# A layer of feed-forward, attention and feed-forward on one core: a group's head projections placed between the feed-forward products of the next group

## The chip, the core and the metric

The kernel runs on one core of one Trainium2 chip. The metric is device microseconds of one execution. In what follows PE is TensorE, PEld its weight loads, DVE is VectorE, ACT is ScalarE, POOL is GpSimd and SP the engine that issues most DMAs.

## What is computed

Input x is 2 x 1024 tokens of 512 floats. Three blocks follow one another, each with a residual:

```
x = x + 0.5 * ffn(layernorm(x))
x = x + attention(layernorm(x))
x = x + 0.5 * ffn(layernorm(x))

ffn(n):       gate = n @ gate_w.T + low-rank term;  up likewise
              (silu(gate) * up) @ down_w.T + low-rank term       (512 -> 1376 -> 512)
attention(n): q = n @ Wq.T (32 heads of 16), k = n @ Wk.T, v = n @ Wv.T (8 heads of 16)
              q and k rotated by position:  q * cos + half_turned(q) * sin
              causal softmax(q k^T / 4) v,  then @ Wo.T
```

## The kernel before

The program is five blocks in a row: `ffn` (the first feed-forward), `projections`, `attention`, `output_projection`, `ffn` again. Each block has its own SBUF tensors, its own streams for the five engines, and ends when all of them have ended. The order on every engine is written out by hand; each engine runs its stream in order and waits on semaphores.

Tokens are worked on in 4 groups of 512 (NGROUP, index t), each of 4 tiles of 128 (TILES, index j). To keep float precision each factor is cut into a high and a low float32r part, and each product is three matmuls (PRODUCTS): high x high, low x high, high x low.

**`ffn`.** A group has 11 chunks (FC, index c) of 128 hidden columns, the last of 96. A chunk is 12 gate matmuls (bank 4), 12 up matmuls (bank 5) and then the 12 down matmuls of the chunk before it (banks 0 to 3, which gather the group's output y). Between PE's steps ACT takes tanh of the gate (L587), DVE makes the two products into `ffn_hid` (L637, L642), ACT casts its high part (L593) and POOL subtracts its low part (L493). A chunk has three places numbered `at` = 3c, 3c+1, 3c+2: before gate, between gate and up, between up and down. At these places the function `turn` puts other work: in group 0 the merging of the low-rank terms into the weights (class WeightMerge, "jobs"), and the layer norm and transposes of the next group's x (class Norm: statistics L335, L342, deviation on POOL L351 and L353, scaling L361, transposes L368 into banks 6 and 7, high part L380, low part L384). The residual (L630) of group t-1 stands on DVE after chunk 0 of group t; SP then stores the new x tiles to DRAM (L460).

**`projections`.** Starts when the first `ffn` has ended. SP loads Wq, Wk, Wv, the first 512 tokens of the new x, and cos and sin in 16 pieces (L727 to L733). PE transposes the weights (L664); ACT and DVE cut them (L670, L675). Then for each group: layer norm and transposes as above, under the name `attn_x`; the product for v (12 matmuls, L788), copied by ACT (L810) and transposed back by PE (L796); four products for q and one for k. Each of these five "steps" goes: DVE half-turns it (stream_shuffle L866), POOL multiplies by sin (L768), DVE multiplies the product by cos (L871), POOL adds (L772), ACT casts a bf16 part (L822), DVE subtracts it (L848), ACT casts the next part (L824), DVE subtracts the last (L852), SP stores three parts (L743). The products go round a ring of four PSUM banks. The next group's statistics, transposes and cuts stand at fixed steps of the group before.

**`attention`** begins with SP's loads of q and k parts (L993) after `projections` has ended.

## Time and profile before

| | us |
|---|---|
| median of 3 runs | 1606.21 (1605.19 to 1606.73) |
| the profiled execution | 1601.44 |
| its span in the trace | 1599.4 |
| PE busy | 1408.8 (88%) |
| DVE, ACT, POOL busy | 762.9, 534.1, 280.0 |

A row of the trace has a start in us from the span's beginning, a duration, the engine, the line in kernel.py, the operation with its tiles, and in brackets how long the engine was idle before it and what ended that. A matmul's duration contains its way through the array; how fast matmuls follow one another is read from their starts. "PEclk" is the clock granted to PE, 1.00 being 2.4 GHz and 0.50 being 1.2 GHz.

### The profile page before, as it was taken

To read this page: it belongs to the slowest core of one execution; us is meant where nothing else is said; L and a number is where in the kernel's file an instruction comes from. 1 tells how busy PE (TensorE), PEld (TensorE's weight loads), DVE (VectorE), ACT (ScalarE), POOL (GpSimd) and SP (SyncE) were. 2 spreads that over 40 slices of the span, in tenths; PEclk is the share of its full clock that TensorE was granted. 3 is DMA by queue.
4 is the path that set the end of the run, shared out by engine and by line. 5 is a ranking of instruction groups with operands and counts; after the bars stand their busy time and mean duration, and the time that the engine had idled before them with its cause. 6 is when DMAs were issued, how large, how long until landed. Compare 5 with 4: busy or idle time off the path is not lost. (4 is left out here: it accounts for less than half of the span.)

```text
span 1599.4 us, 19571 instructions
## 1 busy us (share of the span) xinstructions
PE 1408.8 (88%) x7017; PEld 893.0 (56%) x7017; DVE 762.9 (48%) x1953; ACT 534.1 (33%) x1005; POOL 280.0 (18%) x305
## 2 busy tenths in 40 slices
PE   4999999999766547899999999996666999999999
PEld 3787878878555431222222222221554878878787
DVE  5433222221166668788888888860342223232212
ACT  4222121111122220667767767775111111111111
POOL 1111111111124460111111111111000111111111
PEclk9999999999977775899999999998777999999999
DMA  5210102010233352242332322402962002020100
GB/s 180 71 50 31 49 0 80 1 53 1 73 78 86 83 124 31 36 61 36 50 54 37 57 46 36 66 12 61 231 163 86 1 1 79 1 79 1 53 0 27
DMA packets 95376, 90.57 MB, mean 57 GB/s; under 512 B 50496, under 2 KB 58688, under 8 KB 95280
## 3 DMA queue, kind: packets, MB, share of 16 engines
q1 hardware_dynamic: 91840, 88.97, 23.1%
q8 instruction: 55, 0.90, 0.2%
q10 hardware_dynamic: 3440, 0.36, 0.2%
q14 instruction: 41, 0.34, 0.1%
HBM read 62.82 MB, written 25.95 MB: 56 GB/s over the span
## 5 line engine op out<-in xcount | busy, mean ns | idle before, releaser
L1149 ACT ACTIVATE probs<-psum 128x512 f32<-128x512 f32 (+1 forms) x608 | 313.9, 579 | 134.3 <-PE psum L1085 131.8
L1070 PE MATMUL psum<-k_stack,q_stack 96*128 96x512 bf16 (+3 forms) x768 | 253.6, 349 | 50.1 <-DMA k_stack<-k_parts 28.6
L1175 DVE CUSTOM_DVE_ANT_0 masked_scores<-psum,mask 128x128 bf16<-128x128 f32 (+3 forms) x512 | 234.5, 484 | 37.1 <-PE psum L1070 30.8
L637 DVE SCALAR_TENSOR_TENSOR ffn_hid<-ffn_hid,psum 128x512 f32<-128x512 f32 (+1 forms) x88 | 60.5, 688 | 360.9 <-ACT ffn_hid L587 360.9
L493 POOL TENSOR_TENSOR ffn_hidL<-ffn_hid,ffn_hidH 128x512 fp32r<-128x512 f32 (+1 forms) x88 | 114.1, 1297 | 645.1 <-ACT ffn_hidH L593 645.1
L1085 PE MATMUL psum<-q_stack,k_stack 98*128 98x512 bf16 (+1 forms) x608 | 221.6, 373 | 5.8 <-DMA q_stack<-rowmax_T 3.1
L1070 PEld LDWEIGHTS psum<-k_stack,q_stack 96*128 96x128 bf16 x768 | 74.8, 98 | 245.8 <-DVE rowmax L1175 126.4
L1172 DVE TENSOR_REDUCE rowmax<-psum 128x1 f32<-128x512 f32 x256 | 176.1, 688 | 41.6 <-PE psum L1070 41.5
L1101 PE MATMUL psum<-probs,v_ones 128*32 128x512 f32 (+3 forms) x1536 | 163.4, 498 | 0.3 <-POOL probs L1057 0.3
L587 ACT ACTIVATE ffn_hid<-psum 128x512 f32<-128x512 f32 (+1 forms) x88 | 52.7, 599 | 332.1 <-PE psum L551 332.1
L1057 POOL TENSOR_SCALAR_AFFINE_SELECT probs<-probs 128x512 f32<-128x512 f32 x128 | 81.5, 637 | 425.4 <-ACT probs L1149 425.4
L551 PE MATMUL psum<-ffn_xT_high,gateH 128*128 128x512 f32 (+1 forms) x352 | 142.5, 405 | 2.9 <-DVE gateL L283 1.5
L551 PE MATMUL psum<-ffn_xT_high,upH 128*128 128x512 f32 (+1 forms) x352 | 141.1, 401 | 1.4 <-DVE upL L283 1.4
L551 PE MATMUL psum<-ffn_xT_low,gateH 128*128 128x512 f32 (+1 forms) x352 | 140.2, 398 | 0.0
L593 ACT CAST ffn_hidH<-ffn_hid 128x512 fp32r<-128x512 f32 (+1 forms) x88 | 54.7, 621 | 256.1 <-DVE ffn_hid L642 256.1
L551 PE MATMUL psum<-ffn_xT_high,gateL 128*128 128x512 f32 (+1 forms) x352 | 140.1, 398 | 0.0
L529 PE MATMUL psum<-downH,ffn_hidH 128*128 128x512 f32 (+1 forms) x352 | 140.0, 398 | 0.0
L529 PE MATMUL psum<-downL,ffn_hidH 128*128 128x512 f32 (+1 forms) x352 | 139.2, 396 | 0.0
L551 PE MATMUL psum<-ffn_xT_low,upH 128*128 128x512 f32 (+1 forms) x352 | 139.2, 395 | 0.0
L529 PE MATMUL psum<-downH,ffn_hidL 128*128 128x512 f32 (+1 forms) x352 | 138.8, 394 | 0.0
L551 PE MATMUL psum<-ffn_xT_high,upL 128*128 128x512 f32 (+1 forms) x352 | 138.2, 393 | 0.0
L642 DVE TENSOR_TENSOR ffn_hid<-ffn_hid,psum 128x512 f32<-128x512 f32 (+1 forms) x88 | 60.5, 687 | 117.5 <-PE psum L551 117.5
(115 smaller groups left out, 1673.4 us busy)
## 6 DMA issues: line engine op xcount, KB each, us to landing
q_stack<-q_parts SPq DMA_DIRECT2D x96, 128.0 KB, 4.4
q_parts<-parts SPq DMA_DIRECT2D x48, 128.0 KB, 1.8
ffn_x<-L_attn_x SPq DMA_DIRECT2D x4, 1024.0 KB, 7.1
ffn_res<-L_attn_x SPq DMA_DIRECT2D x4, 1024.0 KB, 5.5
x<-ffn_res SPq DMA_DIRECT2D x16, 256.0 KB, 2.0
attn_x<-x SPq DMA_DIRECT2D x4, 1024.0 KB, 6.1
context<-ctx_out SPq DMA_DIRECT2D x64, 64.0 KB, 2.5
ctx_sb<-context SPq DMA_DIRECT2D x4, 1024.0 KB, 7.5
```

The source lines that it names most:

```text
L493: nc.gpsimd.tensor_tensor(hidL[0:FH[c], n % HBUF, :], hid[0:FH[c], n % HBUF, :], hidH[0:FH[c], n % HBUF, :].bitcast(F32), ALU.subtract).th ...
L529: last = nc.tensor.matmul(psum[:, j, :], (hidH, hidL)[a][0:FH[c], n % HBUF, P * j:P * j + P], down_w[b][0:FH[c], c, :], start=c == 0 and ( ...
L551: last = nc.tensor.matmul(psum[0:FH[c], bank, :], weight[a][:, k, P * c:P * c + FH[c]], (norm.high, norm.low)[b][t % 2][:, k, :], start=k ...
L637: nc.vector.scalar_tensor_tensor(out=slot, in0=slot, scalar=1.0, in1=psum[0:FH[c], GATE, :], op0=ALU.add, op1=ALU.mult).then_inc(gated_don ...
L642: nc.vector.tensor_tensor(slot, slot, psum[0:FH[c], UP, :], ALU.mult).then_inc(hid_done, 1)
L1057: nc.gpsimd.affine_select(out=tile, in_=tile, compare_op=ALU.is_ge, fill=0.0, base=0, pattern=[[0, HPG], [1, P]], channel_multiplier=-1).t ...
L1070: nc.tensor.matmul(psum[:, SM + n % RING, 0:keys], q[0:SROWS, slot, hh, P * qt:P * qt + P], k[0:SROWS, slot, k0:k0 + keys], start=True, st ...
L1085: nc.tensor.matmul(st_tile(g, n), k[0:MROWS, slot, P * kt:P * kt + P], q[0:MROWS, slot, hh:hh + heads, q0:q0 + w], start=True, stop=True). ...
L1101: last = nc.tensor.matmul(psum[32 * hh:32 * hh + 2 * DH, CTX + bank, q0 % BANK:q0 % BANK + w], v[:, slot, kt, :], probs[:, u % PROBS, hh, ...
L1149: nc.scalar.activation(probs[:, u % PROBS, hh:hh + heads, 0:units[u][2]], st_tile(g, a), ACT.Exp, scale=DH ** -0.5).then_inc(st_free, 1)
L1172: nc.vector.tensor_reduce(to, scores, mybir.AxisListType.X, ALU.max).then_inc(sm_free, 1)
L1175: nc.vector.tensor_tensor_reduce(out=unused[:, n % RING, 0:keys], in0=scores, in1=mask[:, BANK - keys:BANK], scale=1.0, scalar=NEG, op0=AL ...
```

## The change

The first `ffn` and `projections` become one block, `feed_forward_and_heads`. The projections of group t-1 (class Heads, with the same instructions per step as before) are placed in the chunks of group t; those of group 3 stand at the end with nothing between them. Of the second `ffn` only the parts for the low-rank merge are gone, which it did not use.

With `at` as above, in groups 1 to 3 (and without feed-forward work in the pass t = 4):

- `at` 0, 1, 2 of group 1: transposes of two weight chunks each, cut by ACT and DVE.
- 3: the residual of group t-1 on DVE. 4: its statistics for the attention's layer norm, read from the SBUF tile `ffn_res` and no longer loaded from DRAM; POOL's deviation. 5: DVE waits until the tile has been stored, then scales it in place. 6, 7: its transposes, two tiles each.
- 8: product for v. 9, 10: q products 0 and 1. 11: the transposes of v. 12, 13, 14: q products 2 and 3, and k. DVE's rotation of each follows at the same place; POOL's two operations stand before the low part of the same chunk's `ffn_hid`; ACT's casts come two steps later, the last two at 15 and 16.
- The next group's x is loaded once the steps have ended, and its statistics are moved from 6 to 9 to 21 to 23, its scaling from 15 to 18 to 26 and 27.

All of this shares PSUM banks 6 and 7 in turn (`uses`, `fill`): PE waits before each use until the use before last has been released (`released`). SBUF is drawn as one map: the four-row scratch `turn`, `rope`, `vT` lies over the room of x and `parts`, `v_out` over that of `ffn_res`, so that x of the next group is loaded after the last step's parts are made, and `ffn_res` after they are stored. The six weight chunks are loaded when x of group 1 has been transposed. cos and sin come as 128 x 512 tables, one half of the positions at a time.

The diff, cut to its core:

```diff
-            pe.wait_ge(self.job_low, before[-1] + 1)
+        if 4 <= n < self.EARLY:
+            pe.wait_ge(self.job_low, n - 3)
...
+class Heads:
...
+        self.wH = place("qkv_wH", [P, DK, P * self.CH], F32R, wide)
+        self.wL = place("qkv_wL", [P, DK, P * self.CH], F32R, wide + 12288)
+        self.cos = place("cos_half", [P, GROUP], F32, wide + 24576)
+        self.sin = place("sin_half", [P, GROUP], F32, wide + 26624)
+        self.turn = [place(f"q_turn{n}", [P, GROUP], F32, at) for n, at in enumerate((x_room, wide + 28672))]
+        self.rope = [place(f"q_rope{n}", [P, GROUP], F32, at)
+                     for n, at in enumerate((x_room + 2048, x_room + 4096, wide + 30720))]
+        self.vT = place("vT", [P, GROUP], F32, x_room + 6144)
+        self.parts = place("parts", [P, self.BUFS, NPART, GROUP], BF16, res_room)
+        self.v_out = place("v_out", [P, GROUP], F32, res_room + 6144)
...
+    def product(self, pe, t, c, bank):
+        if c == self.QC + 1:
+            pe.wait_ge(self.norm.low_done, TILES * t + TILES)
+            pe.wait_ge(self.w_low, self.CH)
+        high, low = self.weights(c)
+        for k in range(DK):
+            for x, y in PRODUCTS:
+                last = self.nc.tensor.matmul(self.psum[:, bank, :], (high, low)[x][:, k, :],
+                                             (self.norm.high, self.norm.low)[y][t % 2][:, k, :],
+                                             start=k == 0 and (x, y) == (0, 0),
+                                             stop=k == DK - 1 and (x, y) == PRODUCTS[-1])
+        last.then_inc(self.qkv_ps, 1)
...
+    def rotate(self, dve, t, c, bank):
+        n = (self.QC + 1) * t + c
+        dve.wait_ge(self.qkv_ps, self.CH * t + c + 2)
+        if n >= self.BUFS:
+            dve.wait_ge(self.roped, n - self.BUFS + 1)
+        self.nc.vector.stream_shuffle(self.turn[n % self.BUFS][:], self.psum[:, bank, :],
+                                      self.halfway).then_inc(self.turned, 1)
+        if c >= self.LAG:
+            self.rest_of(dve, n - self.LAG)
+        if n >= self.ROPES:
+            dve.wait_ge(self.part2, n - self.ROPES + 1)
+        if c == 0:
+            dve.wait_ge(self.tables_in, 2 * 16 * (t + 1))
+        self.nc.vector.tensor_tensor(self.rope[n % self.ROPES][:], self.psum[:, bank, :], self.cos[:],
+                                     ALU.mult).then_inc(self.cos_done, 1)
+        if c >= self.LAG:
+            self.last_part(dve, n - self.LAG)
...
+    def add_sine(self, pool, t, c):
+        n = (self.QC + 1) * t + c
+        turn, rope = self.turn[n % self.BUFS][:], self.rope[n % self.ROPES][:]
+        if c == 0:
+            pool.wait_ge(self.tables_in, 2 * 16 * (t + 1))
+        pool.wait_ge(self.turned, n + 1)
+        self.nc.gpsimd.tensor_tensor(turn, turn, self.sin[:], ALU.mult).then_inc(self.turned_sin, 1)
+        pool.wait_ge(self.turned_sin, n + 1)
+        pool.wait_ge(self.cos_done, n + 1)
+        self.nc.gpsimd.tensor_tensor(rope, rope, turn, ALU.add).then_inc(self.roped, 1)
+    def first_parts(self, act, n):
+        slot, rotated = n % self.BUFS, self.rope[n % self.ROPES][:]
+        act.wait_ge(self.roped, n + 1)
+        if n >= self.BUFS:
+            act.wait_ge(self.parts_stored[slot], 16 * NPART * (n // self.BUFS))
+        self.nc.scalar.copy(self.parts[:, slot, 0, :], rotated).then_inc(self.part0, 1)
+        act.wait_ge(self.rest1, n + 1)
+        self.nc.scalar.copy(self.parts[:, slot, 1, :], rotated).then_inc(self.part1, 1)
...
+        X_TURN = {0: (27, 28, 30, 31), 1: (28, 29, 30, 31)}
+        X_STATS = {0: (6, 7, 8, 9), 1: (21, 22, 23, 23)}
+        X_SCALE = {0: (15, 16, 17, 18), 1: (26, 26, 27, 27)}
+        AGGREGATE = {0: 10, 1: 23}
+        HEADS_AT = {8: ("product", QC + 1), 9: ("product", 0), 10: ("product", 1), 11: ("v", 0), 12: ("product", 2),
+                    13: ("product", 3), 14: ("product", 4)}
...
+        def uses_at(t, at):
+            here = [("merge", n, 0) for n in jobs(t, at)]
+            if t == 1 and at in (0, 1, 2):
+                here += [("weights", 2 * at, 0), ("weights", 2 * at + 1, 0)]
+            if t and at in (6, 7):
+                here += [("x1", t - 1, 2 * (at - 6)), ("x1", t - 1, 2 * (at - 6) + 1)]
+            if t and at in HEADS_AT:
+                kind, c = HEADS_AT[at]
+                here.append((kind, t - 1, c))
+            if t + 1 < NGROUP and at in X_TURN[min(t, 1)]:
+                here.append(("x", t + 1, X_TURN[min(t, 1)].index(at)))
+            return here
...
+            kind, a, b = use
+            return {"merge": (merge.job_low, a + 1), "weights": (heads.w_low, a + 1),
+                    "x": (norm.low_done, TILES * a + b + 1), "x1": (norm1.low_done, TILES * a + b + 1),
+                    "v": (heads.v_done, a + 1),
+                    "product": (heads.vT_done, a + 1) if b == QC + 1 else (heads.cos_done, (QC + 1) * a + b + 1)}[kind]
...
+            def load_x(t):
+                if t > 1:
+                    sp.wait_ge(heads.part2, (QC + 1) * (t - 1))
+                    sp.wait_ge(heads.v_ps, t - 1)
+                sp.wait_ge(norm.xT_ps, TILES * t)
+                sp.dma_start(x[:], src[t].rearrange("(j p) d -> p j d", p=P)).then_inc(x_in, 16)
...
+            sp.wait_ge(merge.job_low, len(merge.jobs))
+            sp.wait_ge(norm.xT_ps, 2 * TILES)
+            heads.load_weights(sp, Wq, Wk, Wv)
+            for t in range(1, NGROUP + 1):
+                store(t - 1)
+                if t == 1:
+                    heads.load_tables(sp, 0, cos, sin)
+                heads.store(sp, t - 1, q_parts, k_parts, values)
+                if t + 1 < NGROUP:
+                    load_x(t + 1)
+                if t < NGROUP:
+                    heads.load_tables(sp, t, cos, sin)
+                    load_res(t)
...
+            def turn(t, at):
+                if t + 1 < NGROUP and at == AGGREGATE[min(t, 1)]:
+                    norm.reciprocal_deviation(pool, t + 1)
+                if t and at == 4:
+                    norm1.reciprocal_deviation(pool, t - 1)
+                if t and at in HEADS_AT:
+                    kind, c = HEADS_AT[at]
+                    if kind == "product" and c <= QC:
+                        heads.add_sine(pool, t - 1, c)
...
+            def fill(use, bank, n):
+                kind, a, b = use
+                if n is not None and n >= 2:
+                    pe.wait_ge(*released(uses[n - 2]))
...
+                if t and at == 3:
+                    for j in range(TILES):
+                        residual(t - 1, j)
+                if t and at == 4:
+                    for j in range(TILES):
+                        norm1.bn_stats(dve, t - 1, j, (y_done, TILES * (t - 1) + j + 1))
+                    norm1.aggregate(dve, t - 1)
+                if t and at == 5:
+                    dve.wait_ge(stored, 16 * TILES * t)
+                    for j in range(TILES):
+                        norm1.scale(dve, t - 1, j)
+                if t and at in (15, 16):
+                    n = (QC + 1) * (t - 1) + QC + 1 - Heads.LAG + at - 15
+                    heads.rest_of(dve, n)
+                    heads.last_part(dve, n)
...
-        ffn(nc, sem, psum, ident, w, x, x1, "ffn1", lora=(gate, up, down))
-        projections(nc, sem, psum, ident, Wq, Wk, Wv, cos, sin, x1, q_parts, k_parts, values)
+        feed_forward_and_heads(nc, sem, psum, ident, w, x, x1, gate, up, down, Wq, Wk, Wv, cos, sin,
+                               q_parts, k_parts, values)
```

DVE around the start of group 1, from the last chunk of group 0. In the kernel before L630 is the residual and L335 the statistics of the next x:

```order
L637 SCALAR_TENSOR_TENSOR ffn_hid<-ffn_hid,psum 96x512
L384 TENSOR_TENSOR ffn_xT_low<-psum,ffn_xT_high 128x4x128
L642 TENSOR_TENSOR ffn_hid<-ffn_hid,psum 96x512
L637 SCALAR_TENSOR_TENSOR ffn_hid<-ffn_hid,psum 128x512
L642 TENSOR_TENSOR ffn_hid<-ffn_hid,psum 128x512
L630 SCALAR_TENSOR_TENSOR ffn_res<-psum,ffn_res 128x512 x4
L637 SCALAR_TENSOR_TENSOR ffn_hid<-ffn_hid,psum 128x512
L642 TENSOR_TENSOR ffn_hid<-ffn_hid,psum 128x512
L335 BN_STATS ffn_stats<-ffn_x 128x6
```

The same place in the changed kernel (L1010 and L1015 are the two products of a chunk, L545 the low parts of the weights, L963 the residual, L411, L417 and L432 the attention's layer norm, L451 the low parts of its transposes):

```order
L545 TENSOR_TENSOR qkv_wL<-psum,qkv_wH 128x4x128 x2
L1015 TENSOR_TENSOR ffn_hid<-ffn_hid,psum 128x512
L545 TENSOR_TENSOR qkv_wL<-psum,qkv_wH 128x4x128 x2
L963 SCALAR_TENSOR_TENSOR ffn_res<-psum,ffn_res 128x512 x4
L1010 SCALAR_TENSOR_TENSOR ffn_hid<-ffn_hid,psum 128x512
L411 BN_STATS attn_stats<-ffn_res 128x6 x4
L417 BN_AGGR attn_moments<-attn_stats 128x2 x4
L1015 TENSOR_TENSOR ffn_hid<-ffn_hid,psum 128x512
L432 TENSOR_SCALAR ffn_res<-ffn_res,attn_moments,attn_rstd 128x512 x4
L451 TENSOR_TENSOR xT_low_51<-psum,xT_high_49 128x4x128 x2
L1010 SCALAR_TENSOR_TENSOR ffn_hid<-ffn_hid,psum 128x512
```

The layer norm of the attention now stands within chunks 1 and 2, between the operations that free banks 4 and 5 for the next gate and up.

POOL in a group, the kernel before (L493 is the low part of a chunk, L351 and L353 the deviation):

```order
L493 TENSOR_TENSOR ffn_hidL<-ffn_hid,ffn_hidH 96x512
L493 TENSOR_TENSOR ffn_hidL<-ffn_hid,ffn_hidH 128x512 x4
L351 TENSOR_SCALAR ffn_var<-ffn_moments 128x4
L353 TENSOR_TENSOR ffn_rstd<-ffn_var,ffn_power 128x4
L493 TENSOR_TENSOR ffn_hidL<-ffn_hid,ffn_hidH 128x512 x6
```

and the changed kernel, from chunk 1 of group 1 to chunk 4 (L819 is the low part, L612 the product with sin, L615 the addition):

```order
L426 TENSOR_SCALAR attn_var<-attn_moments 128x4
L428 TENSOR_TENSOR attn_rstd<-attn_var,attn_power 128x4
L819 TENSOR_TENSOR ffn_hidL<-ffn_hid,ffn_hidH 128x512 x2
L612 TENSOR_TENSOR q_turn_62<-q_turn_62,sin_half 128x512
L615 TENSOR_TENSOR q_rope_64<-q_rope_64,q_turn_62 128x512
L612 TENSOR_TENSOR q_turn_63<-q_turn_63,sin_half 128x512
L615 TENSOR_TENSOR q_rope_65<-q_rope_65,q_turn_63 128x512
L819 TENSOR_TENSOR ffn_hidL<-ffn_hid,ffn_hidH 128x512
L612 TENSOR_TENSOR q_turn_62<-q_turn_62,sin_half 128x512
L615 TENSOR_TENSOR q_rope_66<-q_rope_66,q_turn_62 128x512
```

Two steps' operations now stand before the low part of chunk 3, and three steps' before that of chunk 4.

SP at the end of group 0, before (L455 loads the tile for the residual, L460 stores x, L326 loads x):

```order
L183 DMA w_nat<-L_ffn_up_w 96x512
L177 DMA w_nat<-L_ffn_down_w 128x2x352 x2
L455 DMA ffn_res<-L_attn_x 128x4x512
L460 DMA x<-ffn_res 128x512 x4
L455 DMA ffn_res<-L_attn_x 128x4x512
L326 DMA ffn_x<-L_attn_x 128x4x512
```

and in the changed kernel:

```order
L766 DMA ffn_res<-L_attn_x 128x4x512
L488 DMA qkv_nat_70<-L_attn_Wq 128x4x512
L489 DMA qkv_nat_71<-L_attn_Wk 128x512
L490 DMA qkv_nat_71<-L_attn_Wv 128x512
L771 DMA x<-ffn_res 128x512 x4
L498 DMA cos_half<-rope_cos 128x512
L499 DMA sin_half<-rope_sin 128x512
L510 DMA q_parts<-parts 128x512 x6
L515 DMA values<-v_out 128x8x16 x4
```

The weight loads now stand before the stores of group 0's x, and the load of the next x after the stores of the group's parts.

## Rows read from the trace of the kernel before

**Rows 1.** Busy time in stretches: length, busy us of PE, PEld, DVE, ACT, POOL, clock, DMA.

```profile
60.00:240.00 180.00, 180.00 (x835) 145.38 (x834) 57.46 (x97) 38.78 (x70) 27.74 (x24) 1.00 0.12 39
440.00:480.00 40.00, 25.58 (x106) 21.26 (x107) 24.91 (x49) 8.69 (x18) 10.70 (x10) 0.71 0.32 77
```

**Rows 2.** Timeline: the block's two ends, and the wait for the weights.

```profile
427.86 2.79 DVE L630 SCALAR_TENSOR_TENSOR ffn_res<-psum,ffn_res 128x512 f32<-128x512 f32 x4 [3.09 <-PE psum L529]
...
433.12 0.38 SPq L727 DMA_DIRECT2D qkv_work<-L_attn_Wq  x1
...
441.06 5.38 PE L664 MATMUL psum<-ident,qkv_work 128*128 128x128 f32 x24 [11.14 <-DMA qkv_work<-L_attn_Wv]
...
593.08 1.27 SPq L993 DMA_DIRECT2D q_stack<-q_parts  x3
```

**Rows 3.** Timeline of PE: first gate matmuls of two chunks; a turn's four transposes.

```profile
240.58 0.40 PE L551 MATMUL psum<-ffn_xT_high,gateH 128*128 128x512 f32 x1
...
248.94 0.40 PE L551 MATMUL psum<-ffn_xT_high,gateH 128*128 128x512 f32 x1
...
222.07 0.60 PE L368 MATMUL psum<-ident,ffn_x 128*128 128x128 f32 x4
222.43 0.48 PE L551 MATMUL psum<-ffn_xT_high,gateH 128*128 128x512 f32 x1
```

**Rows 4.** Timeline of DVE, POOL and SP at the start of group 2.

```profile
247.04 2.79 DVE L630 SCALAR_TENSOR_TENSOR ffn_res<-psum,ffn_res 128x512 f32<-128x512 f32 x4
252.57 0.69 DVE L637 SCALAR_TENSOR_TENSOR ffn_hid<-ffn_hid,psum 128x512 f32<-128x512 f32 x1 [2.74 <-ACT ffn_hid L587]
...
256.14 1.29 POOL L493 TENSOR_TENSOR ffn_hidL<-ffn_hid,ffn_hidH 128x512 fp32r<-128x512 f32 x1 [7.08 <-ACT ffn_hidH L593]
...
251.90 0.38 SPq L455 DMA_DIRECT2D ffn_res<-L_attn_x  x1
```

**Rows 5.** Timeline: the attention's layer norm of group 0, and its first product.

```profile
447.61 2.46 DVE L335 BATCH_NORM_STATS2 attn_stats<-attn_x 128x6 f32<-128x512 f32 x4
...
452.18 1.92 DVE L361 TENSOR_SCALAR attn_x<-attn_x,attn_moments,attn_rstd 128x512 f32<-128x512 f32 x4 [1.58 <-POOL attn_rstd L353]
...
452.83 1.94 PE L368 MATMUL psum<-ident,attn_x 128*128 128x128 f32 x8 [6.38 <-issue]
...
458.75 0.79 PE L788 MATMUL psum<-attn_xT_high,qkv_wH 128*128 128x512 f32 x1 [1.40 <-DVE attn_xT_low L384]
...
464.18 0.59 ACT L810 COPY qkv_work<-psum 128x512 f32<-128x512 f32 x1 [6.21 <-PE psum L788]
```

**Rows 6.** Timeline: scaling of a group beside POOL's work; the last group's steps.

```profile
543.39 2.85 DVE L361 TENSOR_SCALAR attn_x<-attn_x,attn_moments,attn_rstd 128x512 f32<-128x512 f32 x4
...
564.03 0.59 ACT L810 COPY qkv_work<-psum 128x512 f32<-128x512 f32 x1 [0.17 <-PE psum L788]
...
573.11 0.74 DVE L866 STREAM_SHUFFLE qkv_work<-psum 128x512 f32<-128x512 f32 x1
...
576.52 0.75 DVE L866 STREAM_SHUFFLE qkv_work<-psum 128x512 f32<-128x512 f32 x1
```

**Rows 7.** The line of the scaling: ns min, median, max of one.

```profile
L361 DVE TENSOR_SCALAR attn_x<-attn_x,attn_moments,attn_rstd x16: 534/540/1512, 452.2 to 545.7; 128x512 f32<-128x512 f32 x16
```

**Rows 8.** Timeline of PE in group 0: the last transposes of group 1's x.

```profile
140.47 0.60 PE L368 MATMUL psum<-ident,ffn_x 128*128 128x128 f32 x4
```

**Rows 9.** Busy time in stretches of group 0, columns as in the first group.

```profile
24.00:33.00 9.00, 6.33 (x35) 5.18 (x36) 5.19 (x8) 5.83 (x10) 0.00 (x0) 1.00 0.72 242
36.30:39.00 2.70, 0.48 (x4) 0.41 (x4) 1.53 (x3) 1.58 (x3) 0.45 (x3) 1.00 0.00 0
41.00:47.20 6.20, 6.08 (x20) 4.75 (x21) 2.61 (x4) 1.76 (x3) 0.64 (x1) 0.50 0.05 12
```

**Rows 10.** Groups of instructions from 440 to 593 us: busy, mean ns of one, idle before.

```profile
L772 POOL TENSOR_TENSOR qkv_work<-qkv_work 128x512 f32<-128x512 f32 x20 | 31.8, 1591 | 1.6
```

**Rows 11.** DMA issues of the page: KB each, median us to landing.

```profile
ffn_x<-L_attn_x SPq DMA_DIRECT2D x4, 1024.0 KB, 7.1
```

More of the change, by code:

```diff
@@ L120, in bank @@
     def bank(self, n):
[L121 removed]
+        return self.bank_of[n]
     def reads(self, job):
@@ L226, in transpose_merge @@
         bank, ident, rows = self.psum[:, self.bank(n), :], self.ident, self.rows(n)
-        before = [p for p in range(n) if self.bank(p) == self.bank(n)]
-        if before:
-            pe.wait_ge(self.job_low, before[-1] + 1)
+        if 4 <= n < self.EARLY:
+            pe.wait_ge(self.job_low, n - 3)
         if kind == "lora":
@@ L391, in ffn @@
+def ffn(nc, sem, psum, ident, w, src, dst, name):
     GATE, UP = 4, 5
@@ L409, in ffn @@
         res = sb(name + "_res", [P, TILES, E], F32)
-        merge = None
-        if lora is not None:
-            gate, up, down = lora
-            merge = WeightMerge(nc, sem, sb, psum, ident, w,
-                                [hid[0:R, 0, :], hid[0:R, 1, :],
-                                 res[:].rearrange("p j d -> p (j d)")[0:R, 0:F]])
-            with nc.sbuf_tensor("w_nat", [P, WeightMerge.NAT, 2, E], F32) as nat:
-                merge.nat = nat
         norm.second_slot(sb, name)
@@ L460, in store @@
                     sp.dma_start(dst[t, P * j:P * j + P, :], res[:, j, :]).then_inc(stored, 16)
-            if merge:
-                for n in range(len(merge.pieces)):
-                    if n == WeightMerge.NAT + 1:
-                        norm.load(sp, src, 1)
-                    merge.load_piece(sp, n, gate[0], up[0], down[0])
-                load_res(0)
-            else:
-                load_res(0)
-                norm.load(sp, src, 1)
+            load_res(0)
+            norm.load(sp, src, 1)
             for t in range(NGROUP):
@@ L562, in _ @@
         def _(act):
-            if merge:
-                merge.load_lora(act, gate, up, down)
-                merge.stack_a_high(act, 0)
             for j in range(TILES):
                 norm.cut_high(act, 0, j)
-            if merge:
-                for n in range(WeightMerge.GATES):
-                    merge.cut_high(act, n)
-                merge.stack_a_high(act, 1)
             def turn(t, at):
```

660 lines of the change are left out of this document (424 added, 236 removed).

## The prediction

> **What bounds the kernel now.** I read the busy time in stretches first. From 60 to 240 us PE is busy in all 180 us at a granted clock of 1.00 [rows 1]: the first feed-forward runs at the pace of its matmuls, with DVE at 57 us, ACT at 39 and POOL at 28 of 180. From 440 to 480 PE is busy in 25.6 of 40 us at a clock of 0.71, while no other engine is full [rows 1]: the projections are a chain of small steps between engines, in which each waits for another. The two ends of that stretch come next, in the timeline [rows 2]: the last residuals end at 427.86 + 2.79 = 430.65, attention's first load goes out at 593.08. The 162.4 us between them are what the change works on. After 593.08 its instructions and their waits are the old ones, and in group 0 only DVE's and POOL's order at equal places shifts a little, so I count no change there.
>
> **The change, part by part.** The sum counts what the changed kernel has in place of these 162.4 us: what is added to PE's stream before the last residuals, and the tail behind them.
>
> *Products of groups 0 to 2.* PE is full there, so each matmul that moves in costs its pace. A chunk of 36 matmuls takes 248.94 - 240.58 = 8.36 us, 0.232 each [rows 3]. Six products of 12, three groups: 216 x 0.232 = 50.2 us.
>
> *Transposes.* Four take 222.43 - 222.07 = 0.36 us, and the matmul behind them lasts 0.48 instead of 0.40, so 0.44 [rows 3]. Per group four fours for x and one for v: 15 x 0.44 = 6.6. The six weight chunks, once: 2.6.
>
> *The layer norm at places 3 to 6.* PE reaches place 6 when chunk 1 ends. Take the boundary of group 2 as the model: chunk 1 begins at 248.94, so its end is 257.30 [rows 3]. DVE's residuals (to 249.83) fit in idle time, but the statistics stand behind the gate's operation, which ends at 252.57 + 0.69 = 253.26 [rows 4]. In the projections PE's first transpose came 452.83 - 447.61 = 5.22 us after the start of the statistics [rows 5]; that gives 258.48, 1.2 us late. The operation on up (0.69) falls into DVE's 1.58 us wait for POOL [rows 5] and is free. The store that DVE waits for is no limit: SP, which waits for the same stores, goes on at 251.90 [rows 4]. But POOL's low part of chunk 1 (1.29 us, at 256.14 in the old order [rows 4]) now falls behind the deviation and onto the scaling. Four scalings took 1.92 us undisturbed [rows 5] and 2.85 beside POOL [rows 6], 0.23 more each; two must be ready, so 0.4 more. I take 1.6 a group, 4.8 in all. Bounds: 1.1 a group, and 3.0 if each of two scalings takes nearly the longest seen, 1.51 [rows 7].
>
> The Trainium skill, "SBUF — State Buffer", section "Who interferes with whom", says that a POOL instruction and a two-port DVE instruction exclude each other for the whole instruction, so that the later one stands still. By that the first scaling could wait for POOL's whole 1.29 us, and this term would be 3 x 2.5 = 7.5 instead of 4.8; the median of 0.540 over 16 scalings [rows 7] shows such a stop as an exception, so the trace agrees only in its longest case.
>
> *The weights.* SP issues them when the last transposes of group 1's x are over, 140.47 + 0.6 = 141.1 [rows 8]. In the projections PE could start 441.06 - 433.12 = 7.94 us after the first issue [rows 2], so at 149.0. PE has only up and down left before group 1: 24 x 0.232 from 140.9, to 146.5. It waits 2.5 us. Bounds 0 (the loads alone on the queue may be quicker) and 4.5.
>
> *The clock behind that wait.* Nearest rows, both in group 0: in 24 to 33 us PE was busy 6.3 of 9 us and kept 1.00; after 36.3 to 39, with 2.2 us idle in one piece, 41 to 47.2 ran at 0.50 [rows 9]. A wait of 2.5 is nearest to the second, so I count 6.2 us at half clock, 3.1 lost. Bounds 0 and 6.
>
> *The steps of the rotation* cost PE nothing more if they keep up. DVE needs 576.52 - 573.11 = 3.4 us a step [rows 6]. Between two products there lie a gate or an up besides the next product, 24 x 0.232 = 5.6 us, so two banks are enough: a bank is released by the cosine product in the middle of a step. POOL's low part of chunk 4 comes behind three pairs of operations. Counting the end of k's product as 0: the cosine product is the third of a step's four DVE operations and ends by 2.7, POOL's addition (1.59 [rows 10]) by 4.4, the low part (1.29) by 5.8; its down products come after another down, gate and up, at 8.4. Covered by 2.6 us. Were that cover gone, PE would stand once a group by the excess. The next x is issued some 10 us after k's product and lands 7.1 later [rows 11]; its statistics come in chunk 7, about 20 us after k's product. Covered narrowly, and DVE has 4 us of slack behind it.
>
> *The tail, group 3 alone.* Statistics to first product as before, 458.75 - 447.61 = 11.1; product for v at the half clock it had there, to the copy at 464.18, 5.4 [rows 5]; from such a copy in the last group (564.03) to attention's first load at 593.08, 29.05 [rows 2, 6]. Sum 45.6. That stretch had four banks, and two cost PE little while DVE sets the pace. Bounds: 43.0 with the v product at full clock, 53 if five steps take 1.9 us longer each than the 3.4.
>
> *Gone:* the reload of x from DRAM, the pause at the block's end and the weight phase before 447.61, 17 us; they lie in the 162.4.
>
> Sum: 50.2 + 6.6 + 2.6 + 4.8 + 2.5 + 3.1 + 45.6 = 115.4, which is 47.0 less than 162.4. Against the profiled execution's own 1601.44 that gives 1554.4; it lies 4.8 below the median of the runs shown, and on the median 1606.2 - 47.0 = **1559.2 us**. With all low bounds the sum is 50.2 + 9.2 + 3.3 + 0 + 0 + 43.0 = 105.7, time 1549.5; with all high ones 50.2 + 9.2 + 9.0 + 4.5 + 6.0 + 53 = 131.9, time 1575.7.
>
> **The rivals.**
>
> *Cheaper, about 1551.* The clock stays up behind the weights' wait, the loads land in 6 us and the v product of the tail runs at 1.00: 3.1 + 2 + 2.6 less, near the low bounds. For it speaks that PE has been full for 100 us before that wait, unlike in [rows 9].
>
> *A coupled wait in each group, about 1574.* Five engines' orders now depend on each other, and one wait that I took as covered may not be: POOL's low part, the x load, or ACT, whose tanh stands behind a cast that waits for DVE. The nearest cover is 2.6 us; a loss of 5 us in each of three groups is 15 us. Against it: DVE and POOL are idle two thirds of a chunk and more [rows 1].
>
> *Not hidden, about 1597.* The steps drag PE to their own pace, and a group costs what it cost alone: from ACT's first copy of v (464.18) to the last (564.03) three groups went by [rows 5, 6], 33.3 us each, against (50.2 + 6.6 + 4.8) / 3 = 20.5 counted here. Three times the difference is 38 of the 47 us. Against it: those 33.3 contain the layer norm's chain, which now lies beside chunks.
>
> *Slower, about 1640.* PE waits for a bank of the pair before every use and the granted clock follows. A wait of 2.2 us with a fall behind it (3.1 us) costs 5.3; of the 11 uses of a group seven are products or v's transposes, 21 in three groups, 111 us in all were all to wait, and about 80 if 15 do. It decides from the ninth such wait on, where 47.0 / 5.3 is used up. Against it: 5.6 us between products against 3.4 for a step. The Trainium skill, "TensorE: Matmul & The Clock Gate", section "A second HAM failure mode: psum-queue depth-cycling", describes just such a loss, where PE pauses between groups of matmuls that cycle through PSUM banks; by it the time would be this 1640, and the trace of before, with four banks, cannot show it for two.
>
> **How the numbers follow.** About 0.2%, 3.2 us, is what a measurement of this kernel tells from no change. Forecast 0.64; cheaper 0.12; coupled 0.14; not hidden 0.04; slower 0.03; something else 0.03, of which 0.01 faster, 0.015 within 0.2% and 0.005 slower. Faster: 0.64 + 0.12 + 0.14 + 0.04 + 0.01 = 0.95; within 0.2%: 0.015; slower: 0.03 + 0.005 = 0.035. The range takes the forecast with its bounds, the cheaper case, and the coupled one where its loss stays under 6 us a group: 1547 to 1577, the low end 2.5 us below the low sum for the spread between executions.
>
> **What would show it.** Right: PE without idle time in groups 1 to 3 but for 1 to 2 us at place 6 behind DVE's scaling of `ffn_res`, and 2 to 3 us at the start of group 1 behind Wv; no wait of PE for the low part of `ffn_hid` or for a bank; last residuals about 500, attention's first load about 546. Wrong: granted clock under 0.95 from 150 to 480 (but for the start of group 1), PE waiting for DVE's cosine product, or a stretch between the last residuals and attention's first load far from 45 us. If the time falls by less than 30 us, a coupled wait is there; if by more than 57, the tail or the products cost less than rows of the projections say.

## The result, and the profile after

The changed kernel takes 1552.19 us (median of four runs, 1550.14 to 1555.41) against 1606.24: a ratio of 0.9666, 95% interval 0.9646 to 0.9686. That is 54.05 us less. 47.0 were forecast, and the time lies 7.0 below the forecast and inside its range. The profiled execution took 1550.68, 50.76 less than the profiled one of before, which is the number that the rows can account for.

The first view is the timeline at the rows that answer to [rows 2, 8]: the last transposes of group 1's x, the first weights' transposes, place 6 in group 1, the last residuals, the tail's first product and first copy, and attention's first load.

```profile
141.49 0.60 PE L438 MATMUL psum<-ident,ffn_x 128*128 128x128 f32 x4
...
149.13 1.06 PE L535 MATMUL psum<-ident,qkv_nat 128*128 128x128 f32 x8 [1.55 <-DMA qkv_nat<-L_attn_Wv]
...
168.84 1.26 POOL L819 TENSOR_TENSOR ffn_hidL<-ffn_hid,ffn_hidH 128x512 fp32r<-128x512 f32 x1
168.97 2.78 DVE L432 TENSOR_SCALAR ffn_res<-ffn_res,attn_moments,attn_rstd 128x512 f32<-128x512 f32 x4 [1.08 <-POOL attn_rstd L428]
...
170.53 1.92 PE L438 MATMUL psum<-ident,ffn_res 128*128 128x128 f32 x8 [1.98 <-DVE ffn_res L432]
...
175.82 1.03 PE L438 MATMUL psum<-ident,ffn_res 128*128 128x128 f32 x8
...
497.82 2.76 DVE L963 SCALAR_TENSOR_TENSOR ffn_res<-psum,ffn_res 128x512 f32<-128x512 f32 x4 [3.08 <-PE psum L864]
...
511.74 0.77 PE L555 MATMUL psum<-xT_high,qkv_wH 128*128 128x512 f32 x1 [1.45 <-DVE xT_low L451]
...
516.43 0.59 ACT L563 COPY vT<-psum 128x512 f32<-128x512 f32 x1 [5.52 <-PE psum L555]
...
545.73 2.68 SPq L1347 DMA_DIRECT2D q_stack<-q_parts  x6
```

The last residuals end at 497.82 + 2.76 = 500.58 (about 500 was forecast), attention's first load goes out at 545.73 (546 was forecast). Up to there 593.08 - 545.73 = 47.35 us are gained. The same stretches that the prediction judged by, columns as in [rows 1], show where PE is not full:

```profile
60.00:142.00 82.00, 82.00 (x408) 67.54 (x407) 30.57 (x53) 22.11 (x42) 11.60 (x10) 1.00 0.15 47
142.00:160.00 18.00, 16.45 (x85) 13.27 (x84) 7.30 (x12) 5.62 (x11) 2.58 (x2) 1.00 0.27 87
160.00:168.00 8.00, 8.00 (x37) 6.51 (x36) 6.23 (x14) 0.67 (x2) 0.40 (x2) 1.00 0.59 199
168.00:175.00 7.00, 5.02 (x20) 4.07 (x19) 4.16 (x6) 1.72 (x3) 2.10 (x2) 0.76 0.00 0
175.00:260.00 85.00, 85.00 (x383) 69.37 (x382) 34.87 (x58) 19.00 (x33) 27.00 (x20) 1.00 0.19 58
260.00:370.00 110.00, 108.02 (x477) 87.73 (x476) 47.31 (x81) 22.61 (x39) 30.79 (x24) 0.98 0.17 54
370.00:470.00 100.00, 98.02 (x436) 79.33 (x435) 40.81 (x67) 21.44 (x38) 28.21 (x21) 0.98 0.16 49
497.00:512.00 15.00, 7.03 (x29) 5.29 (x30) 10.20 (x20) 2.34 (x4) 1.26 (x2) 0.65 0.19 70
512.00:545.00 33.00, 18.75 (x76) 14.81 (x75) 15.69 (x25) 7.16 (x12) 14.96 (x10) 0.81 0.26 68
```

From 60 us to the last residuals PE stands only 1.55 us at the start of group 1 and 1.98 us in each of three groups. But the clock does not behave as forecast: behind the weights' wait it stays at 1.00, and it falls behind the waits at place 6 (0.76 in 168 to 175, of which the part from 170.5 to 174 is at 0.5, the lower level of 1.2 GHz). The cost of one fall is read from the two rows of transposes in the first view. Each holds the eight transposes of two tiles, at place 6 and at place 7, with the gate's 12 matmuls between them. From the first row's start at 170.53 to the second's at 175.82 are 5.29 us; where the clock stays up the same two are 3.71 apart (below), so a fall costs 1.6.

The account of the stretch between the last residuals and attention's load, forecast and measured:

| term | forecast, us | profile after, us | read from |
|---|---|---|---|
| matmuls and transposes added to PE | 59.4 | 56.8 | what is left of (497.82 - 141.49) - (427.86 - 140.47) = 68.9 without the waits and falls below |
| place 6, three waits | 4.8 | 5.9 | 3 x 1.98 |
| clock behind place 6 | not in it | 4.7 | 3 x 1.58 |
| wait for the weights | 2.5 | 1.55 | its row |
| clock behind the weights | 3.1 | 0 | 1.00 in 142 to 160 |
| tail | 45.6 | 45.15 | 545.73 - 500.58 |
| start of the program and group 0 | not in it | 1.0 | 141.49 - 140.47 |
| sum | 115.4 | 115.1 | 162.4 - 47.35 |

The sum is right to 0.3 us, though terms in it are wrong by up to 4.7. That they cancel is luck.

### The profile page after: what moved, and what is told of

It is laid out like the page before. It is cut to its first block and busy times, and to the rows that moved or that the text cites. A ratio compares the mean times of both kernels' runs of the same rounds, so it can differ in the third digit from the quotient of the medians.

```text
span 1548.7 us, 19533 instructions
## 1 busy us (share of the span) xinstructions
PE 1397.4 (90%) x7017; PEld 886.2 (57%) x7017; DVE 760.7 (49%) x1951; ACT 532.4 (34%) x1003; POOL 276.9 (18%) x305
## 5 line engine op out<-in xcount | busy, mean ns | idle before, releaser
L1424 PEld LDWEIGHTS psum<-k_stack,q_stack 96*128 96x128 bf16 x768 | 74.6, 98 | 242.1 <-DVE rowmax L1529 125.2
L819 POOL TENSOR_TENSOR ffn_hidL<-ffn_hid,ffn_hidH 128x512 fp32r<-128x512 f32 (+1 forms) x44 | 58.1, 1320 | 243.0 <-ACT ffn_hidH L940 243.0
L1439 PEld LDWEIGHTS psum<-q_stack,k_stack 98*128 98x128 bf16 x608 | 58.6, 98 | 71.4 <-ACT probs L1503 47.1
L1010 DVE SCALAR_TENSOR_TENSOR ffn_hid<-ffn_hid,psum 128x512 f32<-128x512 f32 (+1 forms) x44 | 30.2, 686 | 121.6 <-ACT ffn_hid L934 121.6
L886 PE MATMUL psum<-xT_high,gateH 128*128 128x512 f32 (+1 forms) x176 | 72.5, 412 | 1.5 <-DVE gateL L282 1.5
L1134 PE MATMUL psum<-ffn_xT_high,gateH 128*128 128x512 f32 (+1 forms) x176 | 71.1, 404 | 1.4 <-DVE ffn_xT_low L383 1.4
L886 PE MATMUL psum<-xT_high,upH 128*128 128x512 f32 (+1 forms) x176 | 71.1, 404 | 1.4 <-DVE upL L282 1.4
L886 PE MATMUL psum<-xT_high,gateL 128*128 128x512 f32 (+1 forms) x176 | 71.0, 403 | 0.0
L886 PE MATMUL psum<-xT_low,gateH 128*128 128x512 f32 (+1 forms) x176 | 70.6, 401 | 0.0
```

What stands on the lines that cost most here:

```text
L819: nc.gpsimd.tensor_tensor(hidL[0:FH[c], n % HBUF, :], hid[0:FH[c], n % HBUF, :], hidH[0:FH[c], n % HBUF, :].bitcast(F32), ALU.subtract).th ...
L886: last = nc.tensor.matmul(psum[0:FH[c], bank, :], weight[a][:, k, P * c:P * c + FH[c]], (high, low)[b][t % 2][:, k, :], start=k == 0 and ( ...
L1134: last = nc.tensor.matmul(psum[0:FH[c], bank, :], weight[a][:, k, P * c:P * c + FH[c]], (norm.high, norm.low)[b][t % 2][:, k, :], start=k ...
L1424: nc.tensor.matmul(psum[:, SM + n % RING, 0:keys], q[0:SROWS, slot, hh, P * qt:P * qt + P], k[0:SROWS, slot, k0:k0 + keys], start=True, st ...
L1439: nc.tensor.matmul(st_tile(g, n), k[0:MROWS, slot, P * kt:P * kt + P], q[0:MROWS, slot, hh:hh + heads, q0:q0 + w], start=True, stop=True). ...
```

## The experiments

Each time is compared with runs of the kernel before on the same chip. "Last residuals" is the start of that row, 496.31 in the repeat that the variants are set against. It contains how late group 1 begins, which differs from execution to execution: the last transposes of group 1's x start at 141.54 in the repeat, and where a variant differs from that by over 0.3 us the text says so.

**The changed kernel once more.**

> The changed kernel once more, unaltered, as a base for its variants: about 1552 us, a ratio of 0.9666 to the kernel before, in its interval of 0.9646 to 0.9686. Two things are open that only a second execution can tell. The first transposes came 2.3 us later than in the kernel before (16.29 against 14.00); if that is the spread of the start, it goes away or changes here, if it belongs to the change, it stays. And PE's first wait for k_stack in attention was 21.7 us instead of 25.2, part of the 3.4 us gained behind attention's start; if that belongs to the change it stays under 22.5.

1550.88 us, ratio 0.9664 (0.9643 to 0.9685). The first transposes came at 16.06 us, 2.06 after the 14.00 of before; PE waited 23.8 us for k_stack, not under 22.5, so that wait changes from one execution to the next. The clock differs too. In the timeline of PE the two rows of transposes of the three groups lie 5.29, 5.26 and 3.72 us apart, behind the same wait:

```profile
170.66 1.43 PE L438 MATMUL psum<-ident,ffn_res 128*128 128x128 f32 x8 [1.98 <-DVE ffn_res L432]
175.95 1.04 PE L438 MATMUL psum<-ident,ffn_res 128*128 128x128 f32 x8
...
286.16 1.09 PE L438 MATMUL psum<-ident,ffn_res 128*128 128x128 f32 x8 [1.98 <-DVE ffn_res L432]
291.42 1.03 PE L438 MATMUL psum<-ident,ffn_res 128*128 128x128 f32 x8
...
401.62 1.08 PE L438 MATMUL psum<-ident,ffn_res 128*128 128x128 f32 x8 [1.98 <-DVE ffn_res L432]
405.34 1.03 PE L438 MATMUL psum<-ident,ffn_res 128*128 128x128 f32 x8
```

**x1 at later places.**

```
-            if t and at in (6, 7):
+            if t and at in (7, 8):
...
-        HEADS_AT = {8: ("product", QC + 1), 9: ("product", 0), ...
+        HEADS_AT = {9: ("product", QC + 1), 10: ("product", 0), ...
...
-                if t and at in (15, 16):
+                if t and at in (16, 17):
```

> The transposes of x1 stand at places 7 and 8 instead of 6 and 7, the seven uses of the heads one place later each, and the last two parts too. Theory: in each of three groups PE stood 1.98 us for the scaling, and then ran eight transposes and some four matmuls at half clock; from 168.55 to 175.82 it did what takes 8 x 0.11 + 12 x 0.232 = 3.7 us at full clock, so 3.6 us were lost a group, 10.8 in all, and they come back: about 1541, ratio 0.960, granted clock 1.00 from 160 to 490. Rival 1, the half clock has another cause than the wait: only the 5.9 us of waiting come back, 1546, ratio 0.963, and the clock still dips in each group. Rival 2, the scaling would be late at any place because DVE's queue sets it: no gain, the wait moves to place 7.

1539.88 us, ratio 0.9594 (0.9570 to 0.9618): 11.0 us less than the repeat, where 10.8 were expected. The last residuals start at 486.68, 9.6 earlier. Three waits of 1.98 and the repeat's two falls of 1.6 account for 9.1 of that. The stretches around the three place 6 waits, of this kernel and then of the changed one:

```profile
160.00:175.00 15.00, 15.00 (x71) 12.27 (x70) 11.03 (x21) 2.78 (x5) 2.53 (x3) 1.00 0.34 106
275.00:290.00 15.00, 15.00 (x75) 12.49 (x74) 10.65 (x20) 4.33 (x8) 3.83 (x4) 1.00 0.01 2
390.00:405.00 15.00, 15.00 (x75) 12.50 (x74) 8.06 (x16) 3.78 (x7) 3.83 (x4) 1.00 0.00 0
```

```profile
160.00:175.00 15.00, 13.02 (x55) 10.58 (x54) 10.39 (x20) 2.39 (x4) 2.50 (x3) 0.89 0.31 106
275.00:290.00 15.00, 13.02 (x55) 10.44 (x54) 9.72 (x19) 2.39 (x4) 3.32 (x4) 0.89 0.19 72
390.00:405.00 15.00, 13.02 (x57) 10.35 (x56) 10.13 (x20) 2.29 (x4) 3.79 (x4) 0.92 0.19 71
```

No wait, no fall: both rivals are out.

**POOL's low part behind the scaling.**

```
                 pool.wait_ge(hidH_done, n + 1)
+                if t and c == 1:
+                    pool.wait_ge(norm1.x_norm, TILES * (t - 1) + 2)
```

> POOL's low part of chunk 1 in groups 1 to 3 waits until DVE has scaled two tiles of x1, so the two no longer run side by side. Theory: POOL made the first scaling 1.41 us long instead of 0.53; then all are 0.48 to 0.53, PE's wait falls from 1.98 to about 1.1 a group, and 2.6 us come back if the clock falls as before (ratio 0.965), up to 8 if a wait of 1.1 us leaves it at 1.00 (ratio 0.962). Rival, POOL has nothing to do with it and the first scaling is long for another cause (the deviation's arrival): the scaling stays at 1.4 and nothing comes back, ratio 0.9666.

1543.95 us, ratio 0.9622 (0.9597 to 0.9646), 6.9 us less; last residuals at 490.87, 5.4 earlier, though group 1's x came 0.4 later. The wait fell to 1.1, and the clock stayed at 1.00 in all three groups. In the timeline:

```profile
169.36 2.90 DVE L432 TENSOR_SCALAR ffn_res<-ffn_res,attn_moments,attn_rstd 128x512 f32<-128x512 f32 x4 [1.08 <-POOL attn_rstd L428]
...
170.05 1.09 PE L438 MATMUL psum<-ident,ffn_res 128*128 128x128 f32 x8 [1.11 <-DVE ffn_res L432]
...
170.50 1.48 POOL L821 TENSOR_TENSOR ffn_hidL<-ffn_hid,ffn_hidH 128x512 fp32r<-128x512 f32 x1 [1.25 <-issue]
...
173.76 1.03 PE L438 MATMUL psum<-ident,ffn_res 128*128 128x128 f32 x8
```

The four scalings take as long as before (2.90 against 2.78), but the long one (1.52) is now the last, which PE's first transposes do not need. Here the two rows of transposes lie 3.71 apart.

**The weight chunks at places 1 to 3.**

```
-            if t == 1 and at in (0, 1, 2):
-                here += [("weights", 2 * at, 0), ("weights", 2 * at + 1, 0)]
+            if t == 1 and at in (1, 2, 3):
+                here += [("weights", 2 * at - 2, 0), ("weights", 2 * at - 1, 0)]
```

> The six weight chunks are transposed at places 1, 2 and 3 of group 1 instead of 0, 1 and 2. Theory: PE's 1.55 us for Wv are gone, because the gate's 12 matmuls (2.8 us) lie ahead of them now; the clock was 1.00 behind that wait, so nothing else comes back: 1.55 us less, a ratio about 0.001 lower. Rival: the last two weight chunks now share place 3 with the residuals on DVE (two cuts of 0.69 more), the scaling comes 1.4 us later, and the wait at place 6 of group 1 grows from 1.98 to 3.4: no gain.

1551.88 us, ratio 0.9662 (0.9639 to 0.9685): the time cannot tell. In the trace PE's wait for Wv is gone, and place 6 of group 1 waits 2.28 instead of 1.98, far less than the rival's 3.4. The last residuals start at 493.92, 2.4 earlier than in the repeat. Group 1's x came 0.7 later (142.21), so from there on 3.1 us are gained, of which 1.6 are a fall less and the rest the wait for Wv less the 0.3 more at place 6.

**The weights loaded late.**

```
-            sp.wait_ge(norm.xT_ps, 2 * TILES)
+            sp.wait_ge(norm.low_done, 2 * TILES)
             heads.load_weights(sp, Wq, Wk, Wv)
```

> SP issues the projection weights' loads when DVE has cut the last tile of group 1's x, instead of when PE has transposed it: about 1.2 us later, so PE's wait for Wv at the start of group 1 grows from 1.5 to about 2.7. Forecast's step, a wait of 2.5 us there is followed by half clock: the granted clock falls in 152 to 160 and PE loses 1.6 (one spell as behind the place 6 waits of 1.98, where two pairs of transposes lay 5.29 us apart instead of 3.71) to 3.1 us. Rival, the clock stays at 1.00 there as behind the 1.5 us waits in four profiles, and only the 1.2 us are lost.

One run, 1554.09 us; the wait became 3.0, and the half clock that the forecast had for a wait of 2.5 came behind it. Stretches of this kernel:

```profile
149.00:152.00 3.00, 0.59 (x6) 0.62 (x7) 0.00 (x0) 0.00 (x0) 0.00 (x0) 1.00 0.51 195
152.00:155.00 3.00, 3.00 (x11) 2.50 (x10) 1.37 (x2) 1.17 (x2) 0.00 (x0) 0.52 0.00 0
155.00:160.00 5.00, 5.00 (x26) 4.14 (x25) 1.89 (x3) 1.56 (x3) 0.00 (x0) 0.95 0.00 0
```

**The kernel before, a second profile.**

> The kernel before, unaltered, for a second profile of it. In all five profiles of the changed kernel and its variants PE's first transposes came at 16.0 to 16.3 us, against 14.00 in the only profile of before, and ACT's fourth load issue took 6.2 to 6.4 us against 3.28. If the start belongs to the change, this profile shows 14.0 and 3.3 again, and the change has cost 2.2 us there that no step of the prediction has; if it is spread, it shows something between 14 and 16.5. In the same way for PE's first product in attention, 10.2 us after attention's first load before, and 7.7, 9.8, 7.8, 9.8 and 9.7 in the five since: if that is spread, a second profile of before differs from 10.2 too.

1606.86 us, near the median. The first transposes came at 13.73 and the fourth issue took 2.84 us, so the later start belongs to the change. PE's first product in attention came 9.95 us after the load, against 10.2 in the first profile, so that varies by itself. The two ends of the stretch in its timeline:

```profile
429.48 2.79 DVE L630 SCALAR_TENSOR_TENSOR ffn_res<-psum,ffn_res 128x512 f32<-128x512 f32 x4 [3.07 <-PE psum L529]
...
597.97 2.21 SPq L993 DMA_DIRECT2D q_stack<-q_parts  x5
```

From 432.27 to 597.97 are 165.7 us, 3.3 more than the 162.4 of [rows 2].

**The heads at one place.**

```
-        HEADS_AT = {8: ("product", QC + 1), 9: ("product", 0), 10: ("product", 1), 11: ("v", 0), ...
+        HEADS_AT = {11: (("product", QC + 1), ("product", 0), ("product", 1), ("v", 0), ("product", 2),
+                         ("product", 3), ("product", 4))}
```

> The seven uses of the heads in each of groups 1 to 3 stand in a row at place 11, with no feed-forward product between them. Forecast's reason: a step takes DVE 3.4 us and a product takes PE 2.8, so with two banks and no gate or up between, PE waits 0.6 us for the cosine product at each of five steps, and about 1 at the first; 4 a group, 12 in all, with a spell of half clock (1.6) in some: 1563 to 1568, ratio 0.974 to 0.977. Rival, the steps need no work between them: in group 3's tail, where the same seven uses stand in a row, PE waited once for the cosine product, 0.96 us, and the five products behind it ran at PE's pace; 1 us a group then, 1554, ratio 0.968, and no other wait. Far over 1568 would mean that ACT's tanh or POOL's low part, queued behind the rotation, holds PE: the coupled wait of the prediction.

1553.83 us, ratio 0.9682 (0.9642 to 0.9722), so the rival holds and the wait that the forecast's reason would give at every step does not come. There are three bank waits in three groups, and nothing else new among PE's waits from 160 to 500 us (total, times, longest):

```profile
PE psum L438 <- DVE ffn_res L432: 6.0, 3, 2.0
PE psum L555 <- DVE q_rope L590: 2.9, 3, 1.0
```

Last residuals at 499.78, 3.5 later than in the repeat. The clock is 1.00 in the 40 us around each of these waits (176 to 216, 291 to 331 and 408 to 448).

**Each product twice.**

```
-        for k in range(DK):
+        for k in [*range(DK)] * (2 if t < NGROUP - 1 else 1):
             for x, y in PRODUCTS:
```

> In groups 1 to 3 each projection of the group before is computed twice, the second overwriting the first in its bank (12 more matmuls a product, 216 more in all; the tail computes its own once). Theory, PE is full and each matmul costs its pace: 216 x 0.232 = 50.1 us more, 1601, ratio 0.998. Rival, part of the moved products ran in time that PE would else have lost (waits at place 6 or for banks): less than 45 us more. Rival 2, the longer products delay the steps behind them until something else waits: over 55.

1598.72 us, ratio 0.9965 (0.9949 to 0.9980): 47.8 more than the repeat's 1550.88. The last residuals start at 544.66, 48.4 later. Group 1's x came 1.1 later here (142.62), and there is a fall less than in the repeat (1.6), so the 216 matmuls cost 48.9, 0.226 each. PE's waits at place 6 and for Wv stay what they were, and there is none for a bank.

**SP's start.**

```
+            sp.wait_ge(merge.ident_ready, 1)
             sp.dma_start(x[:], src[0].rearrange("(j p) d -> p j d", p=P)).then_inc(x_in, 16)
```

> SP's first load waits for POOL's first memset, so SP starts issuing about 1.05 us after the span's start instead of 0.80 (0.95 in the kernel before); nothing else is changed. Theory: in the changed kernel SP begins 0.15 us earlier, its weight loads get ahead of ACT's in the DMA queues, and ACT's issue of up's B (16 us of the start hang on it) takes 6.3 us instead of 2.8 to 3.3. With SP later again, that issue is back at about 3, ACT's table load at 10.0 and PE's first transposes at 13.8 to 14.0, and the run is 2.2 us shorter (1549, ratio 0.965). Rival: the issue's length comes from other parts of the change (the place of the buffers that it fills, or ACT's own issues), and it stays at 6.2 to 6.4 with the first transposes at 16.0 to 16.5.

1549.97 us, ratio 0.9655 (0.9636 to 0.9675); the time alone cannot tell 2 us. The timeline of the start does, first of the changed kernel, then of this one:

```profile
0.80 0.43 SPq L752 DMA_DIRECT2D ffn_x<-L_attn_x  x1
...
3.54 6.42 ACTq L165 DMA_DIRECT2D lora_b_nat<-L_ffn_up_b  x1
...
12.30 1.28 ACT L265 ACT_TABLE_LOAD   x1 [12.30 <-issue]
```

```profile
1.02 0.44 SPq L753 DMA_DIRECT2D ffn_x<-L_attn_x  x1
...
3.34 2.88 ACTq L165 DMA_DIRECT2D lora_b_nat<-L_ffn_up_b  x1
...
9.60 1.28 ACT L265 ACT_TABLE_LOAD   x1 [9.60 <-issue]
...
13.59 1.94 PE L438 MATMUL psum<-ident,ffn_x 128*128 128x128 f32 x8 [13.59 <-DVE ffn_x L432]
```

SP starts 0.22 us later, and ACT's issue takes 2.88 instead of 6.42. Group 1's x comes at 138.92, 2.6 earlier than in the repeat, and the last residuals at 493.46, 2.9 earlier.

**Together.** The first combination is the edit of x1 with that of the weight chunks; the second adds SP's start.

> x1's transposes at places 7 and 8 with the heads one later, and the weight chunks at places 1 to 3: both waits of PE in groups 1 to 3 are gone. Theory: the gains add, 10.9 us for x1 (1550.9 to 1539.9 for the one alone) and 1.5 us for Wv: 1538.4, ratio 0.9585, last residuals' start about 485, PE without any idle time from 60 to that. Rival: the weight cuts at place 3 push DVE's residuals and scaling 1.4 us later, and in group 1 PE waits again at place 7: 1539 to 1540, ratio 0.9594.

> The two later places together with SP's later start. Theory: 2.2 us less than with the two places alone: about 1536, ratio 0.957. Rival: the start stays as it is, and the time is that of the two places alone, 0.9585.

1540.71 us (0.9601, 0.9581 to 0.9620) and 1538.86 us (0.9587, 0.9568 to 0.9606). In both PE has no idle time from 60 us to group 3's last down products, at a clock of 1.00, and the last residuals start at 485.92 and 482.88. Beside x1 alone (486.68, 0.9594) the first is 0.8 us ahead at the last residuals though its group 1 began 0.9 later (142.55 against 141.62), so the weights' place is worth 1.7 us in the trace, the wait of 1.53 for Wv and a little more; the time shows nothing of it. The theory's 1538.4 for the first was too low by 2.3; the time is nearer to the rival's, but the wait that the rival names is not in the trace. SP's start adds 3.0 in the trace, and 1.85 in the time, which alone could not tell it. The second combination beats both kernels, and so does x1's later place by itself.

## Why the prediction was right or wrong

*Products.* Right. PE was full, and moved matmuls cost their pace: computing them a second time cost 48.9 us in the trace where 50.2 were put down for once. All that PE was given, transposes included, cost 56.8 where the prediction had 59.4. The missing 2.6 lie in the pace of the matmuls. In PE's timeline the 18 products of groups 0 to 2 take 2.74 us each instead of the 2.79 put down, 0.9 in all, and the 12 down products of a chunk take 2.74 where the kernel before took 2.80, 2.0 us over 33 chunks. For one chunk, the first down product of the kernel before, with the gate behind it at 248.94 in [rows 3]:

```profile
246.14 0.39 PE L529 MATMUL psum<-downH,ffn_hidH 96*128 96x512 f32 x1
```

and both of the changed kernel:

```profile
272.91 0.40 PE L864 MATMUL psum<-downH,ffn_hidH 96*128 96x512 f32 x1
...
275.65 0.40 PE L886 MATMUL psum<-xT_high,gateH 128*128 128x512 f32 x1
```

Why they are quicker is not shown.

*Place 6.* The wait was there and was undersized, 1.98 against 1.6. Its parts: 1.1 without POOL, as the model from [rows 4, 5] gave (1.2), and 0.9 with POOL's low part beside it, where 0.4 was put down by spreading the slowdown of [rows 6] over four scalings. It is not spread: the first scaling of each group takes 1.41 us (0.53 undisturbed), and PE waits for just that one. The longest of [rows 7], 1.51, was the row to take. The Trainium skill, "SBUF — State Buffer", section "Who interferes with whom", has a POOL instruction and a two-port DVE instruction exclude each other, the later one blocked for the whole of the first. By that, as an estimate, the scaling would have ended its undisturbed 0.53 after POOL's end at 170.10, at 170.63; it ended at 170.38, much nearer to this than to the forecast's 0.23 more for each.

*The clock.* This step failed. The forecast had half clock behind the weights' wait, 3.1 us from the nearest row of a 2.2 us pause, and none behind place 6. What the runs show: no fall behind the waits of 1.1 in three groups, nor behind the waits for Wv of 1.4 to 1.65 us in seven profiles, nor behind the one of 2.28; one behind 3.0; and behind 1.98 at place 6 a fall in 13 of 20 groups (seven profiles, three in the profile after). So the weights' wait, whose load was sized too long (2.5 against 1.55), had no fall behind it at the lengths that it took in seven profiles, while from 1.98 to 2.28 the length of a wait does not tell whether one comes. The waits at place 6 were passed over, though at 1.6 they were listed right beside. And one fall costs 1.6, not 3.1. The step put down 3.1 for the wrong place; the right one cost 4.7 here and 13/20 x 3 x 1.6 = 3.1 a run on the whole, which meets the 3.1 by luck.

*Two banks and the rotation.* Right that PE pays nothing, but the cover of 5.6 us between two products, which was the reason given, was hardly needed. With no feed-forward product between them a group loses one wait of 0.96, where a step of 3.4 against a product of 2.8 should have cost one at every step. In that variant's timeline DVE's later steps do take 3.4 us (in group 1 shuffles start at 201.99 and 205.41). But behind the first two rotated products stand only two of a step's four operations, 1.3 us, and the row ends before DVE's lag reaches PE: the last product starts at 201.56 in a bank that was free at 200.96. So the row is short enough for two banks; a longer one was not run. The Trainium skill, "TensorE: Matmul & The Clock Gate", section "A second HAM failure mode: psum-queue depth-cycling", describes a loss of clock in a kernel whose PE idles briefly between groups of matmuls that cycle through PSUM banks, which was beside the slower rival. Cycling through two banks, even in a row, kept the clock at 1.00 here, with one pause of under 1 us a group. The rivals "coupled", "not hidden" and "slower" are out: no wait of PE for the low part in any group, and none for a bank until the heads stand in a row.

*The rival "cheaper".* The measured 1552.2 lies nearer to its 1551 than to the forecast's 1559.2, but only one of its three conditions holds: the clock stayed up behind the weights' wait. PE could start 6.9 us after the first issue (142.19 in SP's timeline), where it had 6 and the forecast 7.94, and the tail's product for v took 4.7, where it had 2.8 and the forecast 5.4. These three save 4.8, and place 6 takes 5.8 of waits and falls beyond its term, so the time comes near to this rival's for what lies outside the sum (*The median*, below).

*The tail.* 45.15 against 45.6, made of 511.74 - 500.50 = 11.2 to the first product (11.1), 4.7 for it (5.4) and 29.3 behind it (29.05). The upper bound of 53 does not come out of its condition: five steps of 1.9 more are 45.6 + 9.5 = 55.1. Nothing came near it.

*The start* was missed. Nothing in the change speaks of it, but the new block lets SP issue 0.15 us earlier, and ACT's issue of up's B waits twice as long. It cost 2.1 to 2.3 us at the first transposes, and SP's later start brings it back. How much of it is left at group 1's x cannot be told against the kernel before, whose two profiles have that row at 140.47 and 142.11 against 141.49 and 141.54: from the first to these transposes it took 126.5 and 128.4 us, the changed kernel 125.2 and 125.5. So group 0, in which the prediction counted no change, has become somewhat quicker; why is not shown. The Trainium skill, "DMA: Bandwidth & Descriptors", section "Issuing engines are not separate DMA queues", says that DMAs of all issuers interleave on the same 16 DMA engines. The rows fit that, since ACT's issue depends on when SP's loads go out, but they do not show where the two meet; what they show is 3 us of ACT's own time.

*The median* fell 7.0 us more than the sum said. The profiles differ by 47.35 up to attention and by 3.4 behind it; the rest, 4.80 - 1.51 = 3.3, is how far the two profiled runs lie below their medians. The prediction saw the 4.8 and let it stand on both sides. A second profile of before has 3.3 of it inside the very stretch that the change removes. Nor do the 3.4 behind attention's load have to be the change's: from there to the end of the span the two profiles of before took 1006.3 and 1006.9 us, and those of the changed kernel and its variants 1003.0 to 1007.5.

## What to carry to other kernels

When work moves onto a full engine, its matmuls are the easy part of the sum; what is left to gain lies in the short waits at the seams, and here moving one consumer by a single place, with the heads behind it, took away three waits, their clock falls, and 11 us. Where a POOL operation ran beside DVE's row of scalings, one of them was long and the others were not, so price such a wait by the one instruction that the bound engine waits for. And before a stretch of one profiled execution is put down as the gain, look how far that execution lies from the median, since the spread may be inside the stretch that goes.

## What was not expected of the hardware

- Behind one and the same wait of 1.98 us the granted clock fell in 13 of 20 groups and held in 7; a fall cost 1.6 us. What decides between the two is open.
- One POOL operation of 1.26 us beside a scaling makes it 1.41 us instead of 0.53, and moving POOL's operation only moves the long scaling.
- ACT's issue of one load takes 6.25 to 6.67 us in the nine profiles in which SP starts issuing at 0.80 us after the span's start, and 2.74 to 3.28 us in the four in which SP starts at 0.95 to 1.02.
